# Eight double-buffered gate chunks, new engine orders and an early first expert in a one-core transformer block

## The diff under test

The first stage takes the gates of batches 0 and 1, eight chunks, with two chunks in flight, a third bank for x, and the query weights, projections and stores of batch 0 woven in; the attention stage starts with one iteration (-1) in place of five. The lists of steps of all engines and the order of the weight units are new. Storing the accumulator of a batch and loading the next one are two steps of SyncE's list in place of one. In the shared stage the fourth weight chunk is loaded ahead of the pad fills, the fifth and sixth between them; the first expert's weights are loaded there too, and its first two row blocks at the stage's end. ScalarE and VectorE split the first expert's up weights. The reload of x1 moves behind the experts' weight loads.

```diff
-def first_gate(nc, keep, x, fs, cond, w1, u1, bq, bk, bv, bo, w2, u2):
+def first_gates(nc, keep, dr, x, fs, cond, w1, u1, bq, bk, bv, bo, w2, u2, wq):
 
     ident, cols, bqs, par1, par2, one = (keep[k] for k in ("ident", "cols", "bqs", "par1", "par2", "one"))
     ch, cl, x1 = keep["ch"], keep["cl"], keep["x1"]
+    N = 2 * KC
+    XR, QR = 3, RING
...
+            for n in range(KC):
+                sp.dma_start(xin[:, n, :, :], column(x, n)).then_inc(x_in[0], 16)
+            for j in range(QR):
+                load_wq(j)
...
+            for j in range(2):
+                low(j)
             products(0)
-            for n in range(KC):
-                if n + 1 < KC:
+            for n in range(N):
+                if n + 1 < N:
                     products(n + 1)
+                for j in range(2 + 2 * n, min(2 + 2 * n + 2, H)):
+                    low(j)
...
+            def queries(j):
+                pe.wait_ge(u_lo, j + 1)
+                pe.wait_ge(lo_done, KC)
+                if j >= 2:
+                    pe.wait_ge(q_left, j - 1)
+                split_products(nc, psq[j % 2][:], [((qwh[:, j, k, :], qwl[:, j, k, :]), (ch[:, 0, k, :], cl[:, 0, k, :]))
+                                                   for k in range(KC)], True, True).then_inc(q_mm, 1)
...
             keys(0)
-            pe.wait_ge(v_in, 16 * len(vec))
-            nc.tensor.transpose(psv[:], rows[:], ident[0:V_N, 0:V_N]).then_inc(x_T, 1)
-            for n in range(KC):
-                if n + 1 < KC:
+            pe.wait_ge(v_in, 16 * (len(vec) + 1))
+            nc.tensor.transpose(psv, rows[:], ident[0:V_N, 0:V_N]).then_inc(x_T, 1)
+            for n in range(N):
+                if n + 1 < N:
                     keys(n + 1)
-                pe.wait_ge(x_in, 16 * KC)
-                for t in range(TC):
-                    last = nc.tensor.transpose(psx[n][:, t * P:(t + 1) * P], xin[:, n, t, :], ident[:])
-                last.then_inc(x_T, 1)
+                rows_x(n)
+                if n >= KC + 1:
+                    for j in range(4 * (n - KC - 1), 4 * (n - KC)):
+                        queries(j)
+            for j in range(12, H):
+                queries(j)
 
         @block.scalar
         def _(act):
-            for i in range(KC):
-                act.dma_start(kin[:, i, :, :], column(fs, i)).then_inc(k_in[min(i, 1)], 16)
+            for n in range(KC):
+                act.dma_start(kin[:, n, :, :], column(fs, n)).then_inc(k_in[1 if 0 < n < KC else 0], 16)
+
+            def high(j):
+                act.wait_ge(u_in[j % QR], 16 * (j // QR + 1))
+                nc.scalar.activation(qwh[:, j, :, :].rearrange("p k m -> p (k m)"), qraw[:, j % QR, :], ACT.Copy).then_inc(u_hi, 1)
 
             def keys(n):
                 act.wait_ge(k_T, n + 1)
@@ -193,14 +271,31 @@
                 nc.scalar.activation(eu[:, p, :], eu[:, p, :], ACT.Exp).then_inc(exp_done, 1)
 
             def factor(n):
+                i, px = n % KC, psx[n % XR]
                 act.wait_ge(x_T, n + 2)
-                nc.scalar.activation(x1[:, n, :], psx[n][:], ACT.Identity, bias=cols[:, V_BO + n:V_BO + n + 1])
-                nc.scalar.activation(psx[n][:], psx[n][:], ACT.Exp, scale=-1.0).then_inc(factor_steps, 1)
+                if n < KC:
+                    nc.scalar.activation(x1[:, i, :], px[:], ACT.Identity, bias=cols[:, V_BO + i:V_BO + i + 1])
+                else:
+                    if n >= KC + 2:
+                        act.wait_ge(xt_out, 16 * (n - KC - 1))
+                    nc.scalar.activation(xst[:, n % 2, :], px[:], ACT.Identity,
+                                         bias=cols[:, V_BO + i:V_BO + i + 1]).then_inc(x_left, 1)
+                nc.scalar.activation(px[:], px[:], ACT.Exp, scale=-1.0).then_inc(factor_steps, 1)
                 act.wait_ge(factor_steps, 2 * n + 1)
-                nc.scalar.activation(psx[n][:], psx[n][:], ACT.Identity, bias=one[:]).then_inc(factor_steps, 1)
+                nc.scalar.activation(px[:], px[:], ACT.Identity, bias=one[:]).then_inc(factor_steps, 1)
+
+            def c_high(n):
+                act.wait_ge(c_steps, 3 * n + 3)
+                nc.scalar.activation(ch[:, n // KC, n % KC, :], psx[n % XR][:], ACT.Copy).then_inc(hi_done, 1)
+
+            def queries(j):
+                act.wait_ge(q_mm, j + 1)
+                if j >= 2:
+                    act.wait_ge(out_done[j % 2], 16 * (j // 2))
+                nc.scalar.activation(qo[:, j % 2, :], psq[j % 2][:], ACT.Identity, bias=bqs[:, j:j + 1], scale=SCALE).then_inc(q_left, 1)
 
             act.wait_ge(x_T, 1)
-            nc.scalar.activation(cols[:], psv[:], ACT.Copy).then_inc(cols_done, 1)
+            nc.scalar.activation(cols[:], psv, ACT.Copy).then_inc(cols_done, 1)
             act.wait_ge(cols_done, 1)
             nc.scalar.activation(small[:, 0:8], cols[:, V_W1:V_W1 + 8], ACT.Exp).then_inc(s_chain, 1)
             act.wait_ge(s_chain, 1)
@@ -209,37 +304,48 @@
             act.wait_ge(t_chain, 1)
             nc.scalar.activation(small[:, 20:24], small[:, 16:20], ACT.Exp, scale=-1.0).then_inc(s_chain, 1)
             exponentials(0)
-            for n in range(KC):
-                if n + 1 < KC:
+            act.wait_ge(k_in[0], 16)
+            for n in range(KC, N):
+                act.dma_start(kin[:, n, :, :], column(fs, n)).then_inc(k_in[0], 16)
+            high(0)
+            high(1)
+            for n in range(N):
+                if n + 1 < N:
                     keys(n + 1)
                     exponentials(n + 1)
+                for j in range(2 + 2 * n, min(2 + 2 * n + 2, H)):
+                    high(j)
                 factor(n)
                 if n >= 1:
-                    act.wait_ge(c_steps, 3 * n)
-                    nc.scalar.activation(ch[:, 0, n - 1, :], psx[n - 1][:], ACT.Copy).then_inc(hi_done, 1)
-            act.wait_ge(c_steps, 3 * KC)
-            nc.scalar.activation(ch[:, 0, KC - 1, :], psx[KC - 1][:], ACT.Copy).then_inc(hi_done, 1)
+                    c_high(n - 1)
+                if n >= KC + 1:
+                    for j in range(4 * (n - KC - 1), 4 * (n - KC)):
+                        queries(j)
+            c_high(N - 1)
+            for j in range(12, H):
+                queries(j)
...
-PE_START = "Xk".split()
-ACT_START = "u u u u u u u u u u u u u u u u gk ge".split()
-DVE_START = "gm".split()
-POOL_START = "u u u u u u u u u u u u u u u u p1 p2".split()
-SP_START = "u u u u u u u u u u u u u u u u Nx U U U U".split()
+PE_START = "Xk k0 k1".split()
+ACT_START = "u u gk u u ge u u u k0 k1 h0 h1".split()
+DVE_START = "gm k0 k1".split()
+POOL_START = "u u u h0 u p1 u u p2 u h1".split()
+SP_START = "lq u u u u Nx u u u U U U U".split()
 AHEAD = 4
 
 PE_ORDER = (
-    "S0 V0 V1 V2 Xx a0 S1 V3 b0 Q0 Xy A0 a1 K2 b1 Q1 S2 K3 Q2 A1 a2 S3 k0 b2 Q3 A2 Xk a3 k1 b3 P0 A3 P1 R0 R1 O2 O3".split(),
-    "S0 V0 V1 V2 a0 S1 V3 b0 Q0 Xy A0 T0 L0 K2 a1 Q1 S2 b1 K3 Q2 Z A1 T1 S3 L1 a2 k0 b2 Q3 A2 a3 k1 b3 P0 A3 P1 R0 R1 O2 O3".split(),
-    "S0 V0 V1 V2 a0 Xy S1 T0 V3 b0 L0 K2 A0 a1 Z K3 S2 T1 b1 S3 A1 a2 k0 b2 A2 a3 k1 b3 L1 A3 P0 R0 P1 R1 O2 O3".split(),
+    "S0 V0 V1 S1 Xx a0 V2 V3 Q0 b0 K2 Xy A0 a1 Q1 S2 K3 b1 Q2 S3 k0 A1 a2 Q3 b2 A2 a3 k1 b3 Xk A3 P0 R0 P1 R1 O2 O3".split(),
+    "S0 V0 V1 S1 V2 a0 Q0 V3 T0 b0 Xy K2 L0 A0 a1 Q1 K3 b1 S2 Q2 T1 S3 A1 L1 Z a2 k0 Q3 b2 k1 A2 a3 b3 P0 A3 P1 R0 R1 O2 O3".split(),
+    "S0 V0 V1 V2 S1 Xy a0 T0 V3 b0 K2 A0 a1 S2 K3 b1 L0 Z S3 k0 A1 a2 T1 b2 L1 A2 a3 k1 b3 P0 A3 P1 R0 R1 O2 O3".split(),
 )
 ACT_ORDER = (
-    "u u E0 V0 r2 u u V1 N0 V2 gx a0 E1 b0 V3 N1 Q0 u hk u a1 he K2 r3 b1 A0 u u Q1 u E2 K3 u N2 Q2 A1 a2 u E3 k0 b2 u N3 u Q3 gk A2 a3 u k1 b3 gc A3 h0 u ge u h1".split(),
-    "mS0 u mG E0 V0 u u N0 mH0 V1 V2 a0 u E1 V3 b0 u r2 u u Q0 hk u mR0 N1 he A0 K2 r3 a1 mS1 Q1 u E2 b1 K3 u u mH1 u Q2 N2 mR1 E3 a2 A1 b2 u N3 k0 u A2 a3 Q3 u b3 k1 u A3 h0 h1".split(),
-    "mG u u u u E0 mS0 V0 N0 mH0 V1 V2 r2 a0 hk E1 mR0 V3 b0 u N1 u K2 u mS1 he u mH1 a1 A0 r3 K3 E2 b1 N2 E3 a2 A1 b2 u N3 mR1 k0 A2 a3 u b3 k1 h0 h1 A3 u u".split(),
+    "u E0 u V0 N0 V1 r2 u gx u a0 V2 E1 V3 r3 Q0 b0 u N1 K2 hk A0 u a1 he Q1 u u E2 K3 gc b1 u N2 u u Q2 E3 a2 A1 u k0 b2 N3 Q3 A2 a3 u b3 k1 u A3 gk u h0 u h1 ge".split(),
+    "mG u u mS0 E0 V0 r2 N0 V1 E1 V2 r3 mH0 a0 Q0 u V3 mR0 N1 hk b0 u K2 u u he a1 A0 mS1 Q1 u b1 mH1 u K3 u E2 u u Q2 N2 mR1 a2 A1 u k0 E3 b2 Q3 N3 A2 a3 k1 u b3 u h0 u A3 u h1".split(),
+    "mG u u u E0 V0 r2 N0 V1 mS0 V2 E1 hk mH0 a0 u mR0 V3 u b0 N1 K2 he r3 a1 A0 E2 u K3 b1 u u N2 mS1 E3 k0 mH1 a2 A1 u b2 N3 mR1 A2 u a3 u k1 b3 h0 A3 u h1".split(),
 )
 DVE_ORDER = (
-    "M0 ga i0 V0 V1 gb V2 M1 a0 i1 b0 V3 gd hm a1 K2 gr M2 gR A0 i2 b1 K3 gf ha M3 a2 A1 i3 b2 k0 hb A2 a3 b3 k1 gm hd A3 O0 O1 hr hR O2 hf O3".split(),
-    "M0 V0 i0 mX0 mD0 V1 V2 M1 a0 V3 b0 mW0 mD1 i1 hm mA0 mD2 A0 K2 a1 M2 ha mX1 b1 K3 i2 mW1 mP M3 hb mA1 a2 i3 A1 b2 k0 A2 a3 b3 k1 A3 hd O0 hr O1 hR O2 hf O3".split(),
```

(172 more changed lines are left out.)

149 lines of the change are left out of this document (87 added, 62 removed).

## The program it belongs to

```python
def bi_wkv(r, k, v, w, u, time_emb):          # gate, B=4, S=512, C=512; here k = v = fside
    tf = sigmoid(sum(time_emb, -1))
    decay = exp(-exp(w)) * (0.5 + 0.5 * tf)
    ek = exp(min(k, 30)); ekv = ek * v
    nf, df = scan(a * decay + (ekv, ek)); nb, db = the same in reverse
    euk = exp(min(u + k, 30))
    num, den = nf + nb - ekv + euk * v, df + db - ek + euk
    return sigmoid(r) * num / max(den, 1e-8) * (0.8 + 0.2 * tf)

x = x + attention(bi_wkv(x, fside, fside, w1, u1, cond))   # 16 heads of 128, causal, Wq, Wk, Wv, Wo
x = x + ffn(bi_wkv(x, fside, fside, w2, u2, cond))
# ffn: 32 experts (512 x 352 gate and up, 352 x 512 down), top 6 of 2 of 4 groups,
#      plus a shared expert of 704
```

## The kernel as it stood

| what | value |
|---|---|
| median of 3 runs | 2708.72 us (2707.22 to 2718.05) |
| profiled execution | 2714.16 us, span 2712.2 us |
| busy: PE, PEld, DVE, ACT, POOL | 2306.4, 1964.7, 1274.9, 1167.9, 1438.3 us |
| PE busy 0 to 68, 68 to 136, 136 to 203 us | 7.70, 36.29, 32.32 us |
| PE busy 203 to 400, 800 to 1000, 1000 to 1200 us | 178.59, 174.14, 175.95 us |
| PE busy 1424 to 1480, 1480 to 1560, 1600 to 1650 us | 45.81, 56.56, 24.27 us |
| first matmul into the scores | 228.3 us |
| 32 pad fills in SyncE's queue, from 1482.21 us | 44.74 us |

### Its profile

How to read it: one execution, slowest core, us unless ns; L and a number is a source line. 1 busy time by engine, 2 the same in 40 slices (tenths; PEclk the granted TensorE clock), 3 DMA queues, 4 the chain that set the end, 5 groups by cost and what they waited for, 6 DMA issues and landing times. The chain is left out here.

```text
span 2712.2 us, 42056 instructions
## 1 busy us (share of the span) xinstructions
PE 2306.4 (85%) x12059; PEld 1964.7 (72%) x12060; DVE 1274.9 (47%) x2119; ACT 1167.9 (43%) x2504; POOL 1438.3 (53%) x982
## 2 busy tenths in 40 slices
PE   1548999899997998988888687999999889999675
PEld 0336777777875777767677567999898779999554
DVE  7445677676774566575855121222222222222365
ACT  2226666666665765766552012333333223333210
POOL 5456666666663455645572204634257976530276
PEclk6678999999998998988898898999999989999888
DMA  2234333433335444644335515534346665432376
GB/s 49 73 85 125 111 115 114 166 114 113 112 99 168 127 132 152 197 135 151 108 117 206 194 51 171 172 118 165 104 154 199 217 190 173 144 106 77 107 204 179
DMA packets 285670, 372.37 MB, mean 137 GB/s; under 512 B 20212, under 2 KB 187192, under 8 KB 280824
## 3 DMA queue, kind: packets, MB, share of 16 engines
q1 hardware_dynamic: 231224, 252.46, 30.0%
q10 hardware_dynamic: 38976, 68.17, 7.6%
q0 software_dynamic: 15360, 50.34, 5.7%
HBM read 257.66 MB, written 113.25 MB: 137 GB/s over the span
## 5 line engine op out<-in xcount | busy, mean ns | idle before, releaser
L1777 POOL TENSOR_TENSOR we_low<-we_raw,we_high 128x1408 fp32r<-128x1408 f32 (+1 forms) x96 | 317.6, 3308 | 8.0
L1775 POOL TENSOR_SCALAR we_high<-we_raw 128x1408 fp32r<-128x1408 f32 (+1 forms) x96 | 135.1, 1408 | 331.5 <-PE up_e L537 316.0
L1888 DVE TENSOR_TENSOR hT_low<-hT_ps,hT_high 128x256 fp32r<-128x256 f32 x127 | 53.9, 425 | 391.5 <-ACT hT_high L1854 391.5
L1901 DVE TENSOR_TENSOR hidden_e<-silu_e,up_e 128x352 f32<-128x352 f32 x127 | 66.2, 521 | 296.2 <-ACT silu_e L1865 296.2
L537 PE MATMUL gate_e<-we_high,xT_high 128*128 x508 | 177.7, 350 | 31.8 <-POOL we_low L1777 31.5
L1865 ACT ACTIVATE silu_e<-gate_e 128x352 f32<-128x352 f32 x127 | 59.0, 464 | 329.4 <-PE up_e L537 329.4
L537 PE MATMUL proj<-wV_high,c_high 128*128 128x512 f32 x256 | 112.3, 439 | 75.7 <-DVE v_low L1267 75.7
L537 PE MATMUL proj<-c_high,wQ_high 128*128 128x512 f32 x256 | 116.2, 454 | 66.7 <-POOL wQ_low L809 66.7
L1870 ACT ACTIVATE rows_out<-down_e 128x512 f32<-128x512 f32 x127 | 75.9, 597 | 215.5 <-PE down_e L537 215.5
L537 PE MATMUL gate_e<-we_high,xT_low 128*128 x508 | 166.1, 327 | 0.0
L537 PE MATMUL gate_e<-we_low,xT_high 128*128 x508 | 165.7, 326 | 0.0
(11 more groups left out here) (333 smaller groups left out, 7434.3 us busy)
## 6 DMA issues: line engine op xcount, KB each, us to landing
rows_in<-slots_in ACTq DMA_DIRECT2D x129, 256.0 KB, 2.7
slots_out<-rows_out ACTq DMA_DIRECT2D x127, 256.0 KB, 2.1
we_raw<-L_ffn_w_gate SPq DMA_DIRECT2D x32, 704.0 KB, 4.5
we_raw<-L_ffn_w_up SPq DMA_DIRECT2D x32, 704.0 KB, 5.0
w_ring<-L_attn_Wq SPq DMA_DIRECT2D x64, 256.0 KB, 3.0
q_T<-q_out SPq DMA_DIRECT2D x64, 256.0 KB, 2.5
w_ring<-L_attn_Wk SPq DMA_DIRECT2D x64, 256.0 KB, 3.2
w_ring<-L_attn_Wv SPq DMA_DIRECT2D x64, 256.0 KB, 3.2
```

Of the source, the lines that this page charges most:

```text
L1775: nc.gpsimd.tensor_scalar(wh[:, p, at:to], raw[:, at:to], 1.0, 1.0, ALU.mult, ALU.mult).then_inc(w_hi, 1)
L1777: nc.gpsimd.tensor_tensor(wl[:, p, at:to], raw[:, at:to], wh[:, p, at:to].bitcast(F32), ALU.subtract).then_inc(w_split, 1)
L1888: nc.vector.tensor_tensor(htl[:, 0:2, :], psh[:, 0:2 * P].rearrange("p (c t) -> p c t", c=2), hth[:, 0:2, :].bitcast(F32), ALU.subtract)
L1901: nc.vector.tensor_tensor(hb[:], sg[:], psu[:], ALU.mult).then_inc(h_done, 1)
```

## Measured

Run time went down by 6.5%.

The changed kernel takes 2535.2 us (median, 2530.53 to 2538.69) against 2708.1 us before: a ratio of 0.9353 with a 95% interval of 0.9325 to 0.938, about 173 us.

What follows compares the result with a forecast made beforehand. The prediction held TensorE not full in any of the three touched stretches, with VectorE pacing the first stage's gates. Gains of 70 (head), 12 (loop) and 40 us (shared products, first expert) sum to 122: 2587 us, range 2550 to 2630.

Steps and rivals of the forecast that it cites:

- the head: Start to first attention scores: eight double-buffered chunks at 13 us bring first scores from 228.3 to near 158 us; gain 70 us.
- the shared products and the first expert: TensorE's 23.4 us wait behind pad fills goes, some 8 of 25 us at the first expert stay; gain 40 us.
- the loop's term: Attention loop: matmuls and their number stay, engine orders change everywhere and can't be summed; gain 12 us, 20 either way.
- the right wait: Loop: TensorE's largest wait, 75.7 us in 13 pieces behind value evictions, a matter of engine order and ScalarE's awaited loads.
- the forecast's strongest way to the other side: Loop: new orders add 8 us stall in each of 16 iterations, 128 us, ending at 2715 us; slower given 0.03.

## Afterwards

### Why the prediction was wrong

The time fell by 173 us where 122 were forecast, and ended at 2535.2 us, below the range of 2550 to 2630. Three terms were summed: 70 us for the head, 12 for the loop, 40 for the shared products and the first expert. By the two spans they were 62.3, 75.3 and 41.7 us.

**The step that failed is the loop's term.** The forecast named the right wait, said that the new engine orders can't be summed and put 12 us, with 20 either way. Measured are 75.3 us, and with only the lists and weight units of the loop put back the changed kernel takes 2606.7 us against 2535.2: the lists are worth 71.5 us. With the old lists the loop took 1213.1 us behind the old head and 1214.1 behind the new one, so the head has no part in it. This is the main cause of the miss. The row of the old trace, 75.7 us in 13 pieces that TensorE waits behind the value tiles' evictions, was used as a mere hint. All but 2.4 us of it vanished. That it comes so close to the 75.3 us gained is chance: other waits grew, so that TensorE's idle time in the loop fell by 47 us only, and its busy time fell by 28. To forecast from the row, it had to be told apart by iteration:

- **Batches 0 and 1, iterations 1 to 7: 34.0 us.** Each iteration runs two value tiles on the two projection banks and then wants the first bank again, while its eviction on VectorE waits behind a gate scan. TensorE stood 3.3 to 4.6 us in six of these iterations, at granted clocks of 0.98 and 0.95, and 8.8 us in iteration 4. The scan itself stood behind a transfer, SyncE's store of the gate's last result: 3.73 us in iteration 2, 10.57 in iteration 4, 33.8 in all. Without those 3.73 us the first tile's eviction would have ended before TensorE asked for the bank; this is an estimate from the rows of iteration 2, and no run moved that store alone. After, the store heads SyncE's list, the wait is gone, and every iteration takes 68.9 us at a clock of 1.00. TensorE's order matters too: with the third value tile put back ahead of the second head's scores the changed kernel takes 2590.5 us, 55 us more, and iterations 1 to 7 take 75.3 to 77.1 us; in batches 0 and 1 the tile passes three steps of the new list, and batch 2, where it passes the scores alone, stays as it was. TensorE then waits twice, for the third and for the fourth tile (0.95 and 3.94 us in iteration 2).
- **The batch boundary: 17.2 us in iteration 8, 11.9 in iteration 12.** Before, ScalarE stood 25.59 us at iteration 8 on a chunk that SyncE loads behind the accumulator's store and reload, 10.6 us apart (830.49 - 819.91), and evicted no values meanwhile; TensorE stood 19.6 us. With this boundary put back in the changed kernel iteration 8 grew by 9.3 us, 12 by 8.9 and 14 by 5.4, and the whole kernel by 17. Not all of it is explained by this: iteration 8 was 17.2 us longer before, and store and reload were only 3.9 us apart in this run. Splitting the reload from the store is worth nothing at iteration 4: 68.9 us either way. What counts is what stands behind a step that waits.
- **The clock.** Busy time of the same 12059 matmuls fell by 53 us (2306.4 to 2253.8) over the whole span, at a mean granted clock of 0.951 in place of 0.918; 28 us of this lie in the loop and 19 in the head. The forecast named idle time alone in the loop. In iteration 2 the split is 1.7 us of idle time and 1.4 us of clock (68.62 against 67.23 us of busy time), nearly half and half.

**No single list holds the gain.** In the kernel before, moving the second scores ahead of the third value tile gave 31 us by itself. TensorE's new list alone, in batches 0 and 1, cost 149 us (iterations of 90 us); there the new lists of TensorE, ScalarE and VectorE without GpSimd's, SyncE's and the units' cost 35 us. With four more moves in the old lists (VectorE's evictions ahead of the scans, the gate's store first, the routing's chunk load ahead of the accumulator's store, ScalarE's step on that chunk later) it took 2680.6 us against 2678.3: iteration 8 gained 12 us, and iterations 1 to 7 lost 11. No run with a part of the new orders came near the 71.5 us that all six give together. So the forecast's strongest way to the other side, new orders that add a stall of 8 us in each iteration, has a real size: with TensorE's new list alone iterations 1 to 3 grew by 18 to 19 us, with three of the lists by 1 to 5.

**The head** was forecast by the right mechanism and 8 us too high. VectorE paced the chunks at 13.06 us as forecast, but the first scan began at 19 us (16 forecast), the last gate ended near 128 (120 forecast), and the queries ended at 142.3 us where 138 were forecast: ScalarE's list mixes query evictions with the gates, and one chunk took 20.6 us. The last queries, back to back at full clock, took 2.71 us each, less than the 4 to 5 us put. From the last query to the first scores 24 us passed where 20 were put.

**The shared products and the first expert** came out at 41.7 us for 40. The 23.4 us wait behind the pad fills vanished (it was the fourth weight chunk that stood behind them, not the third as the forecast has it); of 25 us at the first expert 9.2 us stayed (3.9 for the rows' load, 5.3 for the split of the second block, which stands on VectorE), where 8 were forecast.

The Trainium skill, in PSUM — Partial Sum Buffer, Engine vs sequencer instructions, says that the queues of ScalarE, VectorE and GpSimd are strict first in, first out, and that matmuls start and complete in program order. By that rule one step that waits holds back every later one, whether it depends on it or not; the trace agrees: 25.59 us of ScalarE for a routing chunk became 19.6 us of TensorE at a value product. The Trainium skill, in Perfetto Trace Analysis, Optimization Strategy, says that the same gap repeating on the engine that should be full can mean too few buffers for the next tile. Here the gap of 3.3 to 4.6 us in six of seven iterations did stand at a bank taken over, yet with all orders new the same two banks sufficed: 68.9 us an iteration.

Iteration 4 took 78.0 us before not for its reload; by the rows it was mostly the gate's store: the scan stood 10.57 us for it, and with the store ahead of the key rows and the reload set apart still 7.08 us, in an iteration of 76.2 us. Open is how the 26.5 us of iterations 12 to 15 divide beyond the 8.9 and 5.4 that the boundary moved in 12 and 14, what the gate's store is worth by itself, and which of GpSimd's list, SyncE's list and the units' order is needed most in batches 0 and 1.

### What to carry to other kernels

Where each engine walks a fixed list, take the largest wait of the fullest engine apart by iteration and by the step that it ends at, follow it back to what released it, and ask for each piece which independent step could stand there. That total belongs in the forecast as a term, with what other waits may grow by and what the clock gives back beside it: here 75.7 us of one wait became 47 us of idle time and 28 us of busy time. Don't judge such a change by one list: the same order that makes an iteration 68.9 us among matching lists made it 90 us among the old ones. And a wait for a transfer belongs as late in an in-order list as its consumer allows, with the load as early as its data allows.

### What the runs showed of the hardware

An idle time cost clock beside itself, but not every time. In the kernel before with the second scores moved ahead, TensorE stood 2.23 us in iteration 2; its matmuls on 512 columns then started every 0.23 us for 1.2 us more, and after that every 0.43 us for 2.6 us, which are steps at 2.4 and at 1.2 GHz. The iteration had a granted clock of 0.98 and took 71.3 us. Iteration 3, with two waits that sum to 2.3 us, had 1.00 and took 69.7 us. The length of a wait alone does not tell which it will be: in the kernel before, waits of 3.3 us came with 0.98, yet iteration 9 with one of 2.4 us had 1.00, and with the old lists behind the new head iteration 1 with one of 3.3 us had 1.00 too. Longer stalls had less, 0.89 at a wait of 19.6 us. The Trainium skill, in TensorE: Matmul & The Clock Gate, The HAM clock gate, names the same two levels and ties the lower one to idleness; the trace agrees in that the slower steps of iteration 2 came behind the wait.

A query projection of 12 matmuls took 2.71 us at the full clock. In the short iterations before, the same projections came 6.0 to 7.3 us apart within a group: TensorE first stood 2.1 to 2.6 us for the weights' low part, and most of the 12 then started 0.43 us apart.
